# Attention and mixture-of-experts block on one core: inputs transposed once and kept in DRAM, probabilities transposed in 32-row strips, new orders within a row

### What is the reference?

```python
# x: (1, 256, 256, 128) f32; D=128, heads H=4, C=64, L=256 tokens a row, E=8 experts, K=2
def _L0_conv_ref(pair_rep, mask, gamma, beta, Wq, Wk, Wv, Wb, Wu, bu, Wo, bo):
    x = _layernorm(pair_rep, gamma, beta)
    q = x @ Wq * C ** (-0.5); k = x @ Wk; v = x @ Wv          # (n, s, s, H, C) each
    dpa = jnp.einsum('nsqhc,nsvhc->nsqvh', k, q)
    pair_bias = x @ Wb
    dpa = dpa + (1e9 * (mask - 1.0))[:, None, :, :, None]
    attention = jax.nn.softmax(dpa + pair_bias[:, None], axis=3)
    out = jnp.einsum('nsqvh,nsvhc->nsqhc', attention, v)
    out = out * jax.nn.sigmoid(x @ Wu + bu)
    return (out @ Wo + bo) * mask[..., None]
def _L0_ffn_ref(x, router_w, router_b, expert_w, expert_b):
    router_probs = jax.nn.softmax(x @ router_w + router_b, axis=-1)
    top_p, top_i = jax.lax.top_k(router_probs, K)
    top_p = top_p / jnp.sum(top_p, axis=-1, keepdims=True)
    expert_out = jnp.einsum('bnd,edc->bnec', x, expert_w) + expert_b
    return jnp.einsum('bnk,bnkc->bnc', top_p, jnp.take_along_axis(expert_out, top_i[..., None], axis=2))
x = x + _L0_conv_ref(_ln_c(x), ...)
t = x as (1, 65536, 128);  out = t + _L0_ffn_ref(_ln_t(t), ...)
```

### What was edited?

The first pass writes its transposed, normalised and scaled inputs (the tile `xt1`, now in two buffers) to DRAM, and the second pass reads a row of them from there into `xt_f`. The second pass no longer reads `xin`, normalises it on POOL, transposes it on PE and scales it on ACT. The probabilities are transposed in strips of 32 rows, each to a bank of its own, where they were halves of 64 rows in two pairs of banks; the tokens and the router's weights are transposed in halves of 64 rows. The gate of the router takes a difference made on POOL and one ACT instruction, where it was two. The token normalisation multiplies and adds. The banks are shared out anew, the parts of each engine's step stand in a new order and partly on another row of the pipeline, and the bias matmul stands ahead of the output projection as a part of its own.

```diff
+        xt_pairs = nc.dram_tensor("inputs_t", (ROWS // 2, P, 2 * L), F32, kind="Internal").ap()
-        SC_BANK = (B[6], B[4], B[5], B[7])
-        PT_BANKS = (psum[:, 0:2], psum[:, 2:4])
-        XT_BANK = B[1]
+        SC_BANK = (B[7], B[4], B[7], B[4])
+        PT_BANKS = psum[:, 0:4]
...
-        ln_table = sb("ln_table", [P, ROWS, 2 * T])
-        xt1 = sb("xt1", [P, PAIRS, 2 * L])
+        xt1 = sb("xt1", [P, 2, PAIRS, 2 * L])
...
@@ SyncE, first pass
+                if on[3]:
+                    for q in range(PAIRS):
+                        till(sp, xt1_s, PAIRS * n[3] - PAIRS + 1 + q)
+                        sp.dma_start(one(xt_pairs, PAIRS * (n[3] - 1) + q), xt1[:, (off - 3) % 2, q])\
+                            .then_inc(xt1_moved[(off - 3) % 2], 16)
@@ SyncE, second pass
-                    till(sp, xn_s, n[0])
-                    sp.dma_start(xin[:, off % 4], one(x_row, n[0] + 3)).then_inc(x_in[off % 4], 16)
+                    till(sp, xtlo_s, n[0])
+                    sp.dma_start(xt_f[:, off % 4], one(xt_pairs, 2 * j + off // 2 + 2)[:, off % 2 * L:(off % 2 + 1) * L])\
+                        .then_inc(xt_in[off % 4], 16)
@@ TensorE, second pass
-                def inputs_transposed(k):
-                    till(pe, xn_s, n[k])
-                    for t in range(T):
-                        mm = transpose(XT_BANK[:, t * P:(t + 1) * P], xn[:, (off - k) % 2, t])
-                    mm.then_inc(xt_ready, 1)
...
-                            col = ((h // 2 * T + t) * T + a) * HALF
-                            for half in range(2):
-                                part = slice(half * HALF, (half + 1) * HALF)
-                                mm = nc.tensor.transpose(PT_BANKS[h % 2][:, half, col:col + HALF],
+                            col = ((h * T + t) * T + a) * STRIP
+                            for strip in range(4):
+                                part = slice(strip * STRIP, (strip + 1) * STRIP)
+                                mm = nc.tensor.transpose(PT_BANKS[:, strip, col:col + STRIP],
                                                          prob[part, (off - k) % 2, h, a, t * P:(t + 1) * P],
                                                          ident[part, part])
...
                 def tokens_transposed(k):
                     for t in range(T):
-                        mm = transpose(TT_BANK[:, t * P:(t + 1) * P], tn[:, (off - k) % 2, t])
+                        for half in range(2):
+                            part = slice(half * HALF, (half + 1) * HALF)
+                            mm = nc.tensor.transpose(TT_BANKS[:, half, t * HALF:(t + 1) * HALF],
+                                                     tn[part, (off - k) % 2, t], ident[part, part])
@@ ScalarE, second pass
-                def inputs_scaled(k):
-                    nc.scalar.activation(xt_f[:, (off - k) % 2], XT_BANK[:, 0:L], ACT.Identity, bias=bet[:], scale=gam[:])\
-                        .then_inc(xtf_s, 1)
...
                 def probs_out(h, k):
-                    till(act, pt_ready[h], n[k])
-                    till(act, pt_ready[(h + 2) % H], n[k])
+                    for g in range(H):
+                        till(act, pt_ready[g], n[k])
...
                 def router_gate(k):
-                    for t in range(T):
-                        last = nc.scalar.activation(th_g[:, t:t + 1], top[:, t, 1:2], ACT.Tanh,
-                                                    bias=top[:, t, 0:1], scale=-1.0)
+                    nc.scalar.activation(th_g[:], gap[:], ACT.Tanh).then_inc(thg_s, 1)
@@ GpSimd, second pass
-                def norm_row(k): ...
-                def normalise(k): ...
+                    Q.tensor_scalar(neg_mean[:], mv2[:, :, 0], -1.0, 0.0, ALU.mult, ALU.add)
+                    Q.tensor_tensor(nmr[:], neg_mean[:], rstd2[:], ALU.mult).then_inc(nmr_s, 1)
+                    Q.tensor_tensor(gap[:], top[:, :, 0], top[:, :, 1], ALU.subtract).then_inc(gap_s, 1)
@@ the order of a TensorE step after the change
+ experts C0(4), weighted_biases(5), experts A0(5), project_queries(0), project_values(1), project_gates(1),
+ output(3), project_keys(0), probs_transposed(0, 3, 1, 2 of row 2), experts B0(4), experts A1(4), scores(0, 0),
+ attend(1, 2), attend(0, 2), weights_transposed(4), tokens_transposed(3), scores(1, 0), experts B1(4),
+ bias_row(2), experts C1(3)
```

More of the change, by code:

```diff
@@ L41, in metaformer_kernel @@
     HALF = P // 2
+    STRIP = P // 4
     BLK = HC // P
@@ L73, in metaformer_kernel @@
         B = [psum[:, k] for k in range(8)]
-        SC_BANK = (B[6], B[4], B[5], B[7])
-        PT_BANKS = (psum[:, 0:2], psum[:, 2:4])
-        XT_BANK = B[1]
[L78 to L89, removed]
+        SC_BANK = (B[7], B[4], B[7], B[4])
+        PT_BANKS = psum[:, 0:4]
+        Q_BANK = B[2]
+        K_BANK = B[7]
+        U_BANK = B[0]
+        V_BANK = B[1]
+        AT_BANK = B[6]
+        WO_BANK = B[5]
+        TT_BANKS = psum[:, 2:4]
+        WT_BANKS = psum[:, 0:2]
+        WB_BANK = B[0]
+        EC_BANK = (B[3], B[6])
+        EA_BANK = (B[7], B[6])
+        EB_BANK = (B[5], B[1])
         ident = sb("ident", [P, P])
@@ L292, in till_alone, with halves, halves_of @@
             eng.nop(nofuse=True)
+        def halves(ap):
+            return ap.rearrange("p (t k j) -> p k t j", k=2, j=HALF)
+        def halves_of(pair):
+            return pair[:, :, 0:T * HALF].rearrange("p k (t j) -> p k t j", j=HALF)
         def one(ap, r):
@@ L396, in step1 @@
                     bias_of_groups(0, EARLY)
+                if m == GROUPS:
+                    sp.wait_ge(xt1_moved[0], 16 * PAIRS)
+                    for r in range(4):
+                        sp.dma_start(xt_f[:, r], xt_pairs[r // 2][:, r % 2 * L:(r % 2 + 1) * L]).then_inc(xt_in[r], 16)
+                if on[3]:
[3 more added lines that the diff above has]
+                            .then_inc(xt1_moved[(off - 3) % 2], 16)
                 if on[4]:
@@ L405, in _ @@
             bias_of_groups(EARLY, GROUPS)
+            for par in range(2):
+                sp.wait_ge(xt1_moved[par], 16 * PAIRS * GROUPS // 2)
             def step2(j, off, i):
@@ L449, in step1 @@
                         till(pe, xt1_s, PAIRS * n[2] - PAIRS + 1 + q)
-                        nc.tensor.matmul(B[off % 2][q * WB_COLS:(q + 1) * WB_COLS, :], wb[:], xt1[:, q],
+                        nc.tensor.matmul(B[off % 2][q * WB_COLS:(q + 1) * WB_COLS, :], wb[:], xt1[:, off % 2, q],
                                          start=True, stop=True).then_inc(pb_ready, 1)
@@ L592, in weights_transposed @@
                     till(pe, w3hi_s, n[k])
-                    till(pe, w3lo_s, n[k])
-                    transpose(WT_BANK[:, 0:P], w3[:]).then_inc(wT_ready, 1)
+                    till_alone(pe, w3lo_s, n[k])
+                    for half in range(2):
+                        part = slice(half * HALF, (half + 1) * HALF)
+                        mm = nc.tensor.transpose(WT_BANKS[:, half, 0:HALF], w3[part], ident[part, part])
+                    mm.then_inc(wT_ready, 1)
                 def weighted_biases(k):
@@ new lines, in step2 @@
+                    weighted_biases(5)
+                    turn(2, (lgt_s[4], n[0] - 1), (lgt_s[5], n[0] - 1), (lgt_s[0], n[0] - 1), (lgt_s[1], n[0] - 1),
+                         (klo_s, n[0] - 1), (ya_s[0], n[5] - 1))
+                    experts(EA_BANK[0], 0, 0, EXC * D, ea_ready[0], 5)
+                if on[0]:
+                    turn(1, (ttlo_s, n[3] - 1), (pT_s[0], n[2] - 1), (pT_s[1], n[2] - 1), (pT_s[2], n[2] - 1),
+                         (pT_s[3], n[2] - 1), (qlo_s, n[0] - 1))
@@ L655, in step2 @@
                     project_gates(1)
+                if on[3]:
+                    output(3)
+                if on[0]:
+                    turn(1, (ya_s[0], n[5]), (lgt_s[4], n[0] - 1), (lgt_s[5], n[0] - 1), (lgt_s[0], n[0] - 1),
+                         (lgt_s[1], n[0] - 1), (klo_s, n[0] - 1))
+                    project_keys(0)
+                if on[2]:
+                    turn(1, (thu_s, n[1]), (x1w_s, n[5]), (wT_s, n[4] - 1), (pT_s[0], n[2] - 1), (pT_s[1], n[2] - 1),
+                         (pT_s[2], n[2] - 1), (pT_s[3], n[2] - 1))
+                    turn(1, (v_s_s, n[1]), (yb_s[1], n[4] - 1), (wT_s, n[4] - 1), (pT_s[0], n[2] - 1),
+                         (pT_s[1], n[2] - 1), (pT_s[2], n[2] - 1), (pT_s[3], n[2] - 1))
+                    turn(1, (qlo_s, n[0]), (ttlo_s, n[3] - 1), (pT_s[0], n[2] - 1), (pT_s[1], n[2] - 1),
+                         (pT_s[2], n[2] - 1), (pT_s[3], n[2] - 1))
+                    turn(1, (yc_s[0], n[4]), (ttlo_s, n[3] - 1), (pT_s[0], n[2] - 1), (pT_s[1], n[2] - 1),
+                         (pT_s[2], n[2] - 1), (pT_s[3], n[2] - 1))
+                    probs_transposed(0, 2)
+                    probs_transposed(3, 2)
+                    probs_transposed(1, 2)
+                    probs_transposed(2, 2)
@@ new lines, in step2 @@
+                if on[2]:
```

(144 more changed lines are left out.)

217 lines of the change are left out of this document (54 added, 163 removed).

### What did one profiled run look like?

How to read it: one execution, slowest core, us unless ns; L and a number is a source line. 1 busy time by engine, 2 the same in 40 slices (tenths; PEclk the granted TensorE clock), 3 DMA queues, 4 the chain that set the end, 5 groups by cost and what they waited for, 6 DMA issues and landing times. The chain is left out here.

```text
span 3465.3 us, 129528 instructions
## 1 busy us (share of the span) xinstructions
PE 3369.7 (97%) x33796; PEld 2882.1 (83%) x33796; DVE 2949.4 (85%) x13540; ACT 3238.1 (93%) x9601; POOL 2957.3 (85%) x5348
## 2 busy tenths in 40 slices
PE   6879999999999999999999999999999999999997
PEld 2348888888888888888888888888888888888886
DVE  8968888888888888888888888888888888888885
ACT  7979999999999999999999999999999999999995
POOL 7857888888888888888888888888888888888887
PEclk9989999999999999999999999999999999999998
DMA  6520111101111111111111111111111111001110
GB/s 199 179 71 28 32 32 32 30 30 30 31 32 32 32 32 32 32 32 32 32 32 32 32 32 32 32 32 32 32 32 32 32 32 31 30 31 31 32 33 15
DMA packets 148515, 138.41 MB, mean 40 GB/s; under 512 B 14660, under 2 KB 147704, under 8 KB 148344
## 3 DMA queue, kind: packets, MB, share of 16 engines
q1 hardware_dynamic: 148472, 137.92, 13.0%
HBM read 103.26 MB, written 34.60 MB: 40 GB/s over the span
## 5 line engine op out<-in xcount | busy, mean ns | idle before, releaser
L741 ACT ACTIVATE prob<-prob,neg_max 128x256 f32<-128x256 f32 x2048 | 1022.9, 513 | 1.1 <-DVE neg_max L967 1.1
L967 DVE CUSTOM_DVE_ANT_0 prob<-bank,neg_bias 128x256 f32<-128x256 f32 x2048 | 779.6, 418 | 247.1 <-PE bank L532 244.6
L1054 DVE TENSOR_TENSOR Y<-bank,wt 128x384 f32<-128x384 f32 (+1 forms) x1536 | 735.6, 506 | 27.2 <-PE bank L470 14.2
L749 ACT ACTIVATE prob<-prob,rsum 128x256 f32<-128x256 f32 x1536 | 703.4, 513 | 0.0
L1235 POOL TENSOR_TENSOR Y<-Y 128x512 f32<-128x512 f32 x512 | 661.0, 1291 | 0.0
L758 ACT COPY pT<-bank 128x512 f32<-128x512 f32 x1024 | 526.0, 600 | 131.3 <-PE bank L547 129.5
L470 PE MATMUL bank<-we_hi,tt_hi 128*128 128x384 f32 (+1 forms) x1536 | 541.8, 353 | 1.1 <-ACT pT L758 1.0
L561 PE MATMUL bank<-pT,v_s 128*64 128x256 f32 x4096 | 501.7, 387 | 0.1
L470 PE MATMUL bank<-we_lo,tt_hi 128*128 128x384 f32 (+1 forms) x1536 | 491.9, 320 | 0.0
L470 PE MATMUL bank<-we_hi,tt_lo 128*128 128x384 f32 (+1 forms) x1536 | 491.0, 320 | 0.0
L741 ACT ACTIVATION_READ_ACCUMULATOR prob<-prob,neg_max 128x1 f32 x2048 | 417.1, 204 | 0.0
(11 more groups left out here) (130 smaller groups left out, 10354.1 us busy)
## 6 DMA issues: line engine op xcount, KB each, us to landing
xg<-in_x_dram SPq DMA_DIRECT2D x32, 1024.0 KB, 5.7
xin<-in_x_dram SPq DMA_DIRECT2D x256, 128.0 KB, 2.0
xres<-in_x_dram SPq DMA_DIRECT2D x256, 128.0 KB, 2.1
out_dram<-outb SPq DMA_DIRECT2D x256, 128.0 KB, 1.9
pair_bias<-pb SPq DMA_DIRECT2D x128, 8.0 KB
neg_bias<-pair_bias SPq DMA_DIRECT2D x1, 896.0 KB, 5.3
stage_e<-in_L_ffn_expert_w_dram SPq DMA_DIRECT2D x1, 512.0 KB, 7.1
mask_q<-in_L_conv_mask_dram SPq DMA_DIRECT2D x1, 256.0 KB, 2.9
```

Of the source, the lines that this page charges most:

```text
L741: nc.scalar.activation(prob[:, (off - k) % 2, h, a], prob[:, (off - k) % 2, h, a], ACT.Exp, scale=-1.0, bias=neg_max[:, (off - k) % 2, h, ...
L749: last = nc.scalar.activation(prob[:, (off - k) % 2, h, a], prob[:, (off - k) % 2, h, a], ACT.Copy, scale=rsum[:, (off - k) % 2, h, a:a + 1])
L967: V.tensor_tensor_reduce(prob[:, (off - k) % 2, h, a], SC_BANK[h][:, a * L:(a + 1) * L], neg_bias[:, h, a], 1.0, 0.0, ALU.add, ALU.min, ne ...
L1054: V.tensor_tensor(Y[:, (off - k) % 2, t, first * D:(first + num) * D] .rearrange("p (e c) -> p e c", e=num), bank[:, 0:num * D].rearrange( ...
```

### How fast was the old version?

| | |
|---|---|
| time, median of 3 (lowest to highest) | 3463.82 us (3462.7 to 3464.76) |
| the profiled execution's own time, and its span | 3467.12 us, 3465.3 us |
| PE (TensorE matmuls) busy | 3369.7 us, 97% |
| PEld (weight loads, beside PE) busy | 2882.1 us, 83% |
| ACT busy | 3238.1 us, 93% |
| DVE busy | 2949.4 us, 85% |
| POOL busy | 2957.3 us, 85% |
| HBM read, written | 103.26 MB, 34.60 MB |

### Faster or slower?

New time over old: 1.0078, so slower.

The changed kernel takes 3490.09 us (median of 4, 3488.17 to 3493.79) where the kernel before took 3463.26 us (median of 4): a ratio of 1.0078, with a 95% interval of 1.0062 to 1.0094. It is slower by 27 us; 119 us faster was forecast.

What follows compares the result with a forecast made beforehand. The prediction took PE to bound the second pass: 12.51 us a step falling to about 11.9 gains 155 us, the first pass costs 30, so 3464 - 155 + 30, about 3340 us; it predicted 3345 us, range 3235 to 3470.

Steps and rivals of the forecast that it cites:

- the transposed inputs: Second pass, PE: the inputs' transposes go, which hold PE 0.31 us a step.
- strips: Probabilities' transposes on PE: sixteen sets of four strips at about 41 to 46 ns take 0.7 us, 0.3 us a step saved.
- halves: Second pass, PE: transposing the tokens and the router's weights in halves saves about 0.1 us a step.
- waits: Second pass: 0.1 us a step taken off, as all four heads fill banks 0 to 3 before ACT may empty them.
- the first pass: First pass: 33.6 MB more written would fill the DMA engines beyond their time; the pass grows by 30 us.
- The bound: Second pass: PE sets it, busy 3163 of 3180 us; ACT stays below PE.
- a set that costs what a pair did: Probabilities' transposes: the between case, a strip set costs 64 ns like a pair of halves; ends near 3420 us.
- The way to the other side: Probabilities' transposes: strips keep 32 ns each, 64 take 2.05 us; ends near 3650 us; slower in all 0.19.

### Why was the prediction wrong?

The forecast was 3345 us, from three terms: the transposed inputs, strips and halves save 0.7 us of PE a step, less 0.1 for waits, which makes 155 us; the first pass costs 30. Measured were 3490 us, and a step that went from 12.444 to 12.408 us (the prediction's 12.51 us is one single step). Of the 0.6 us that a step was to lose it lost 0.04. Two steps of the prediction failed: the strips, counted at 0.3 us a step, gave 0.03 at most; and two more changes of the tile's shape a step, which have no term in it, cost 0.34 us. Together that is 0.6 us a step. The main cause that the kernel did not get faster is this second one: PE's new order lost at the changes of shape what it had saved on the inputs' transposes. What made it slower is the first pass with 16 us and the filling and draining of the pipeline with 18 us, against 8 us gained in between.

**The bound.** That PE sets the second pass was right for the kernel before: with the inputs through DRAM alone, and everything else as it was, the step fell from 12.44 to 12.16 us and the kernel took 3405 us, 58 us less. The 0.31 us of PE a step for the inputs' transposes was read well, at 0.28 us.

**The strips: the term that was sized wrong.** From 110 ns for a full transpose and 64 ns for a pair of halves the prediction drew a line to 41 to 46 ns for a set of four strips, and counted 0.3 us a step. A set takes 61 ns. Putting the halves back in the changed kernel made it 5 us slower, not 75. A line through two sizes was carried on to a third. Yet a set of strips needs twice as many instructions as a pair of halves, and each of its four weight loads is still 128 columns wide. What stops the fall at some 60 ns was not measured by itself. The prediction had named this case, a set that costs what a pair did, and had put it near 3420 us; so the strips alone explain about 75 of the 145 us that it missed. The Trainium skill, in "TensorE: Matmul & The Clock Gate", Measured speedup vs the span model, gives 3.07 times for four row tiles with 512 columns each; with 32 columns this case's trace shows hardly a gain over two row tiles, 61 ns against 64.

**The changes of shape: the term that was missing.** The new order of PE's step takes the transposes of the probabilities away from the scores and puts the second scores behind attention, so the tile's shape changes six times a step and not four. Each change costs about 0.09 us in front and 0.05 to 0.1 us behind the first matmul after it, 0.17 us in the mean, in the changed kernel as in the one before. Where one part was moved in the kernel before so that two more changes arose, these places took 0.34 us a step more. (That kernel took 3711 us, since a new wait and its after-effects took another 0.65 us a step; so the price comes from the distances in its trace and not from its time.) That is as much as the inputs' transposes had held PE. The Trainium skill, "TensorEngine Tiling (Array Packing)", Key Properties, says that a change of the tiling mode drains TensorE; the trace agrees, with 0.17 us for each.

**The waits: named, but given 0.1 us without a look at the loop they close.** Strips lie in all four banks, so no head can be transposed before DVE has read the experts' result in bank 3, and DVE waits in its turn for the experts and for attention behind the transposes. The size was nearly met: by the starts the changed kernel loses 0.03 us a step ahead of the strips and 0.08 us ahead of the second scores. That is in part luck: the prediction had tied its 0.1 us to ACT's emptying of the banks, which bears on the second place only. And the loop would have stopped the forecast gain. Leaving four matmuls (0.47 us a step of PE) out of the changed kernel gave 8 us, and its step stayed at 12.36 us, with PE waiting 0.46 us ahead of the strips. With halves, two heads of which are transposed ahead of the wait for bank 3, the kernel took 3463.5 us, and without the same four matmuls 3380.5 us. So the wait would have held the step near 12.36 us even with a PE as light as forecast.

**The sum of the steps.** The rest of the change costs 0.25 us a step over the inputs through DRAM alone (12.408 less 12.160). About 0.10 of this are waits, which vanish in the kernel with halves and two heads ahead of the wait. In that kernel 0.16 is left in PE's own distances (12.321 less 12.160): 0.34 us for two more changes of shape, less 0.10 us that halves save for tokens and router's weights, and smaller things on both sides. One of these is a stop among the experts' matmuls in every fourth step of that kernel, which takes 12.51 us where the other three take 12.25. Its cause was not looked for.

**The ends.** The first pass costs 16 us and not 30: its DMA engines had room, at 93% busy they moved 298 GB/s. But the pipeline's filling and draining grew by 18 us (the first 17 steps 8 us, the last 15 steps 11 us, less 1 at the very end), and the prediction had no term for them. With the inputs through DRAM alone they did not grow; so it is the new orders, or the parts that stand on another row, that do it. Which of them was not tried. Without this and the first pass the change would be faster by 8 us, a fraction of a per cent.

**The way to the other side.** The prediction saw slowness come only from strips that cost 32 ns each, 3650 us. They cost 15 ns; the time came out slower by another way.

### What carries over to other kernels?

Count, beside the matmuls, how often PE's order changes the shape of its tile, and keep parts of one shape side by side: here a change cost about 0.17 us, more than a full transpose (0.11 us). A layout that needs several banks at once waits for the last reader of any of them; follow that reader's order round to the same point of the next step before taking an engine's busy time for the bound. When one limit is lifted, look for the next one: four matmuls fewer were worth 8 us or 83, by whether the wait for that bank was open. After an experiment look where in the step its gain stands: two heads transposed ahead of that wait brought 0.10 us a step, most of which stood at another place. Try a change of many parts part by part: here one part was worth 58 us and the rest cost 85.

### What did the runs show of the hardware?

PE shows as busy all through the changes of shape (2796 of 2800 us between 400 and 3200 us), since matmuls in flight cover them; only the distances between starts show them. The same goes for short waits: 0.56 us between two starts appeared as 0.28 us of idle time. A change of the tile's shape costs 0.17 us in the mean. A set of row tiles seems to have a floor: 110 ns for one full transpose, 64 ns for two halves, 61 ns for four quarters. The first split product behind plain float32 transposes or matmuls of the same shape is followed after 0.20 us where the next takes 0.12. Wait instructions in a row in PE's queue start 0.106 us apart even when nothing is waited for, and the changed kernel has some 35 of them a step where the one before had 29. And moving three matmuls in PE's order, with nothing added, cost 248 us (3710.5 against 3463.0), nearly half of it (0.46 of 0.99 us a step) by a wait for a bank whose reader had come later.
